# Summing neighbours ahead of the linear layer in a two-layer graph and mixture-of-experts kernel

**Trace summary.** One profiled execution on the slowest core, in us unless ns is written; L12 is line 12 of the kernel. 1 busy time (PEld: TensorE's weight loads), 2 busy tenths in 40 slices (PEclk: granted clock), 3 DMA queues, 4 the chain that ended last, 5 costly groups with the idle time before them and its releaser, 6 DMA issues. The chain is left out here.

```text
span 2021.4 us, 45751 instructions
## 1 busy us (share of the span) xinstructions
PE 1912.3 (95%) x13735; PEld 1771.5 (88%) x13736; DVE 1431.6 (71%) x4731; ACT 1250.3 (62%) x2745; POOL 801.6 (40%) x800
## 2 busy tenths in 40 slices
PE   4899999999999999999999999996699999999997
PEld 3799999899899989989989999984599999999997
DVE  5788888788788888878878888867755555433332
ACT  3576666676666766667666666653366666555554
POOL 2111233233333233332332323325344444677777
PEclk8899999999999999999999999986799999999999
DMA  4300112111121112111121111103443444677775
GB/s 125 64 22 22 44 50 79 44 43 43 50 79 43 44 44 74 54 44 43 46 78 49 43 43 58 39 22 131 123 131 123 126 125 138 130 127 129 123 127 72
DMA packets 125295, 151.36 MB, mean 75 GB/s; under 512 B 17904, under 2 KB 112667, under 8 KB 125085
## 3 DMA queue, kind: packets, MB, share of 16 engines
q1 hardware_dynamic: 84902, 79.92, 14.9%
q0 software_dynamic: 38784, 67.82, 14.0%
q10 hardware_dynamic: 1402, 1.08, 0.2%
HBM read 76.69 MB, written 74.15 MB: 75 GB/s over the span
## 5 line engine op out<-in xcount | busy, mean ns | idle before, releaser
L1287 POOL TENSOR_TENSOR rs<-vp,minus_half 128x4 f32<-128x4 f32 (+1 forms) x128 | 170.3, 1330 | 874.4 <-DVE vp L811 511.7
L1304 POOL DMA_INDIRECT routed<-pay,idx x248 | 245.5, 990 | 87.4 <-issue 87.1
L1335 POOL DMA_INDIRECT out<-ysb,isel x136 | 211.3, 1554 | 68.7 <-issue 51.1
L1240 DVE TENSOR_TENSOR hTl<-bank,hTh 128x512 fp32r<-128x512 f32 x136 | 94.1, 692 | 200.5 <-ACT hTh L720 200.5
L720 ACT ACTIVATE hTh<-bank 128x512 fp32r<-128x512 f32 x136 | 81.2, 597 | 220.4 <-PE bank L1604 220.4
L1332 POOL DMA_INDIRECT out<-ysb,isel x136 | 133.9, 984 | 171.4 <-DVE ysb L1250 148.6
L802 DVE BATCH_NORM_STATS2 st<-x 128x6 f32<-128x256 f32 x512 | 179.1, 413 | 20.9 <-issue 15.5
L1363 PE MATMUL bank<-xThB,w0h 128*128 128x512 f32 x384 | 182.7, 476 | 0.0
L1364 PE MATMUL bank<-xTlB,w0h 128*128 128x512 f32 x384 | 169.6, 442 | 0.0
L1365 PE MATMUL bank<-xThB,w0l 128*128 128x512 f32 x384 | 169.1, 440 | 0.0
L517 ACT ACTIVATE hh<-bank 128x512 fp32r<-128x512 f32 x192 | 115.1, 601 | 86.6 <-PE bank L1365 86.4
(11 more groups left out here) (263 smaller groups left out, 6710.0 us busy)
## 6 DMA issues: line engine op xcount, KB each, us to landing
g<-routed SPq DMA_DIRECT2D x272, 130.5 KB, 2.4
adj<-in_adj SPq DMA_DIRECT2D x31, 512.0 KB, 5.5
x<-in_x SPq DMA_DIRECT2D x31, 512.0 KB, 4.3
out<-ysb,isel POOLq DMA_INDIRECT x272, 3.5
routed<-cst SPq DMA_DIRECT2D x32, 130.5 KB
routed<-pay,idx POOLq DMA_INDIRECT x256, 4.3
w1l<-in_w SPq DMA_DIRECT2D x16, 256.0 KB, 5.4
adj<-in_adj ACTq DMA_DIRECT2D x1, 512.0 KB
```

Source lines behind the costliest of these rows:

```text
L1287: G.tensor_tensor(rs[q][:, 0:cols], vp[q][:, 0:cols], minus_half[:, 0:cols], ALU.pow).then_inc(pow_ready[q], 1)
L1304: G.indirect_dma_start(out=routed[i], out_offset=bass.IndirectOffsetOnAxis(ap=idx[s][:, i, t:t + 1], axis=0), in_=pay[s][:, t, :], in_offs ...
L1335: G.indirect_dma_start(out=out, out_offset=at, in_=ysb[q][:, i, :], in_offset=None, bounds_check=TOK - 1, oob_is_err=False, compute_op=ALU ...
```

**Old kernel.**

- time, median of 3 runs: 2023.14 us (2022.98 to 2023.43)
- the profiled execution's own time, its span: 2023.23 us, 2021.4 us
- TensorE busy in the span: 1912.3 us (95%)
- VectorE, ScalarE, GpSimd busy: 1431.6 (71%), 1250.3 (62%), 801.6 us (40%)
- first stage: to about 1290 us of the span, 32 pairs
- second stage, 1290 to 1990 us: TensorE busy 653.56 of 700 us

**Task.**

```python
def _L0_gnn_ref(node_features, adj_matrix, W, b):
    degree = jnp.sum(adj_matrix, axis=-1)
    d_inv_sqrt = jnp.power(degree, -0.5)          # 0 where infinite
    norm_adj = adj_matrix * d_inv_sqrt[:, :, None] * d_inv_sqrt[:, None, :]
    transformed = jnp.einsum('bnf,of->bno', node_features, W) + b
    return jax.nn.relu(jnp.einsum('bnm,bmo->bno', norm_adj, transformed))

# _L1_gnn_ref: the same with A + I, (degree + 1e-8) ** -0.5 and a row mask
x = x + _L0_gnn_ref(_layernorm(x), adj, W0, b0)
x = x + _L0_ffn_ref(_layernorm(x), ...)   # shared MLP + 2 of 4 experts by router logits
x = x + _L1_gnn_ref(_layernorm(x), adj, nodemask, W1, b1)
x = x + _L1_ffn_ref(_layernorm(x), ...)   # tokens + 2 of 8 experts, GELU
```

**Modification.** The convolution multiplies the split normalized rows by the turned adjacency first (`aggregate`, jobs `Z0`, `Z1`), which gives the sum already turned, and then by the weight (`linear`, jobs `M0`, `M1`). The turns `xT0` and `xT2` leave the list. The normalized rows are scaled in the normalization itself, with factors that GpSimd forms, and split from SBUF (`rows_split`, `rows_low`). The self loops are added to the stored adjacency by GpSimd between the two layers (`add_loops`). The order of jobs in all four `step` functions is changed: TensorE begins with the router logits `RL` and the turn `xT1`, `POS` comes behind two expert products, and the next pair's degrees, normalization and split come later.

```diff
+            def rows_split(n, q, src, dst):
+
+                act.wait_ge(xn_ready[q], val(n, 1, 1))
+                nc.scalar.activation(dst[:, :, :].rearrange("p a b -> p (a b)"), src[:, :, :].rearrange("p a b -> p (a b)"), ACT.Copy).then_inc(rows_hi[q], 1)
...
             def norm(n, q, src, dst):
 
                 act.wait_ge(rstd_ready[q], val(n, 1, 1))
+                factor, shift = (rows_sc[q][:, 0:T], rows_sc[q][:, T:2 * T]) if q in rows_sc else (rs[q][:, 0:T], rs[q][:, 12:16])
                 for t in range(T):
-                    ins = nc.scalar.activation(dst[:, t, 0:D], src[:, t, :], ACT.Identity, scale=rs[q][:, t:t + 1], bias=rs[q][:, 12 + t:13 + t])
+                    ins = nc.scalar.activation(dst[:, t, 0:D], src[:, t, :], ACT.Identity, scale=factor[:, t:t + 1], bias=shift[:, t:t + 1])
...
                 if k[1] == 0 and k[2] == 0:
                     act.wait_ge(x_loaded[0], 16)
                     norm(a, "0", x[0], xnA)
+                    rows_split(a, "0", xnA, xhA)
                     split_high(0)
-                    lead_rows(a)
                     lead_adj(a)
-                if A:
-                    act.wait_ge(scale_ready, val(a, 1, 1))
-                    high_scaled("T0g0", a, ThA, 0, dsc[slot(a)][:, 0, :])
+                flat = lambda t, q: t[:, q, :, :].rearrange("p a b -> p (a b)")
                 if B:
...
                 if A:
-                    high_scaled("T0g1", a, ThA, 1, dsc[slot(a)][:, 0, :])
+                    for q in range(2):
+                        high(f"Z0g{q}", a, flat(ZhA, q))
                 if C_:
                     norm(c, "2", x[slot(c)], xnY)
+                    rows_split(c, "2", xnY, xhY)
+                if B or E_:
+                    act.wait_ge(shift_ready, val(b, 1, 1))
+                    nc.scalar.activation(ch["ex"][:, :, :], ch["key"][:, :, :], ACT.Exp).then_inc(exp_ready, 1)
+                if B:
+                    for m in range(2):
+                        high(f"S1m{m}", b, hh[:, m, :], ACT.Relu)
                 if D_:
                     if d[1] != 0 or d[2] >= RING:
                         act.wait_ge(scattered[slot(d)], scatter_value(d))
                     norm(d, "3", x[slot(d)], pay[slot(d)])
                 if B or E_:
-                    act.wait_ge(shift_ready, val(b, 1, 1))
-                    nc.scalar.activation(ch["ex"][:, :, :], ch["key"][:, :, :], ACT.Exp).then_inc(exp_ready, 1)
-                if B:
-                    for m in range(2):
-                        high(f"S1m{m}", b, hh[:, m, :], ACT.Relu)
-                if starts(k):
-                    degrees(nxt)
-                if B or E_:
                     act.wait_ge(diff_ready, val(b, 1, 1))
                     nc.scalar.activation(ch["pr"][:, 0:T, :], ch["w"][:, 0:T, :], ACT.Exp).then_inc(exp2_ready, 1)
-                if C_:
-                    for i in range(KD):
-                        high_lifted(f"xT2k{i}", c, xThY[:, i, :])
                 if A:
+                    act.wait_ge(scale_ready, val(a, 1, 1))
                     for q in range(2):
                         conv_out("M0", a, q, dsc[slot(a)][:, 0, :])
...
                 if C_:
                     for q in range(2):
-                        high_scaled(f"T1g{q}", c, ThY, q, dsc[slot(c)][:, 1, :])
+                        high(f"Z1g{q}", c, flat(ZhY, q))
                 if D_:
                     router_in(d, 0)
                 if B:
                     high("E1e2", b, hh[:, 0, :], ACT.Relu)
+                if starts(k):
+                    degrees(nxt)
+                if B:
...
-                if starts(k):
-                    norm(nxt, "0", x[slot(nxt)], xnA)
                 if B:
...
-                if C_:
-                    conv_out("M1", c, 1, dsc[slot(c)][:, 2, :])
...
-                if starts(k):
-                    lead_rows(nxt)
                 if A:
                     if k[1] == 0 and k[2] == 0:
                         act.wait_ge(w_ready, 7)
                     norm(a, "1", x[slot(a)], xnB)
                 if starts(k):
                     lead_adj(nxt)
+                    norm(nxt, "0", x[slot(nxt)], xnA)
+                    rows_split(nxt, "0", xnA, xhA)
+                if C_:
+                    conv_out("M1", c, 1, dsc[slot(c)][:, 2, :])
 
...
+            def rows_low(n, q, src, hi, dst):
+
+                dve.wait_ge(rows_hi[q], val(n, 1, 1))
+                flat = lambda t: t[:, :, :].rearrange("p a b -> p (a b)")
+                V.tensor_tensor(flat(dst), flat(src), flat(hi).bitcast(fp32), ALU.subtract).then_inc(rows_lo[q], 1)
...
             def scales(n):
                 dve.wait_ge(rstd_ready["0"], val(n, 1, 1))
                 s = slot(n)
-                V.tensor_tensor(dsc[s][:, 0, :], rs["0"][:, 4:8], nz[:, :], ALU.mult)
                 V.tensor_copy(dsc[s][:, 1, :], rs["0"][:, 8:12])
                 V.tensor_tensor(dsc[s][:, 2, :], rs["0"][:, 8:12], mask_cols[:, rows_of(n, T, T)], ALU.mult).then_inc(scale_ready, 1)
...
                 if k[1] == 0 and k[2] == 0:
-                    lead_rows(a)
+                    rows_low(a, "0", xnA, xhA, xlA)
                     lead_adj(a)
+                if B:
+                    for i in range(KD):
+                        low_lifted(f"xT1k{i}", b, xTlB[:, i, :], xThB[:, i, :].bitcast(fp32))
                 if C_:
                     stats(c, "2", x[slot(c)])
-                if B:
-                    for i in range(KD):
-                        low_lifted(f"xT1k{i}", b, xTlB[:, i, :], xThB[:, i, :].bitcast(fp32))
                 if D_:
                     summed(d, "M1")
                     stats(d, "3", x[slot(d)])
                 if A:
-                    low_scaled("T0g0", a, TlA, ThA, 0, dsc[slot(a)][:, 0, :])
+                    low("Z0g0", a, flat(ZlA, 0), flat(ZhA, 0).bitcast(fp32))
                 go()
                 go()
                 if A:
-                    low_scaled("T0g1", a, TlA, ThA, 1, dsc[slot(a)][:, 0, :])
+                    low("Z0g1", a, flat(ZlA, 1), flat(ZhA, 1).bitcast(fp32))
                 go()
                 go()
                 go()
+                go()
+                go()
+                if B:
+                    low("S1m0", b, hl[:, 0, :], hh[:, 0, :].bitcast(fp32), ALU.max)
+                go()
+                if B:
+                    low("S1m1", b, hl[:, 1, :], hh[:, 1, :].bitcast(fp32), ALU.max)
                 if D_:
                     row_scales(d)
-                go()
-                go()
-                if B:
-                    low("S1m0", b, hl[:, 0, :], hh[:, 0, :].bitcast(fp32), ALU.max)
-                go()
-                if B:
-                    low("S1m1", b, hl[:, 1, :], hh[:, 1, :].bitcast(fp32), ALU.max)
-                for i in range(KD):
-                    if C_:
-                        low_lifted(f"xT2k{i}", c, xTlY[:, i, :], xThY[:, i, :].bitcast(fp32))
+                if C_:
+                    rows_low(c, "2", xnY, xhY, xlY)
                 for mark in chain:
                     if mark == "gates":
...
                 for q in range(2):
                     if C_:
-                        low_scaled(f"T1g{q}", c, TlY, ThY, q, dsc[slot(c)][:, 1, :])
-                if starts(k):
-                    dve.wait_ge(x_loaded[slot(nxt)], x_value(nxt))
-                    stats(nxt, "0", x[slot(nxt)])
-                    degree_factors(nxt)
+                        low(f"Z1g{q}", c, flat(ZlY, q), flat(ZhY, q).bitcast(fp32))
+                if A:
+                    summed(a, "M0")
+                    stats(a, "1", x[slot(a)])
...
                         low(f"E1e{2 + i}", b, hl[:, i, :], hh[:, i, :].bitcast(fp32), ALU.max)
-                if A:
-                    summed(a, "M0")
-                    stats(a, "1", x[slot(a)])
-                if C_:
-                    residual(c, "M1", 0)
+                if starts(k):
+                    dve.wait_ge(x_loaded[slot(nxt)], x_value(nxt))
+                    stats(nxt, "0", x[slot(nxt)])
+                    degree_factors(nxt)
                 if B:
                     for i in range(2):
...
                 if C_:
-                    residual(c, "M1", 1)
+                    residual(c, "M1", 0)
...
-                if starts(k):
-                    lead_rows(nxt)
                 if B:
                     gated_sum(b, 0)
                 if starts(k):
+                    lead_adj(nxt)
+                if B:
+                    gated_sum(b, 1)
+                if starts(k):
                     scales(nxt)
-                    lead_adj(nxt)
-                if B:
-                    gated_sum(b, 1)
+                    rows_low(nxt, "0", xnA, xhA, xlA)
+                if C_:
+                    residual(c, "M1", 1)
+                if B:
                     for q in range(2):
                         dve.wait_ge(bank_free[BANK[f"O1g{q}"]], val(b, USES[BANK[f"O1g{q}"]], USE[f"O1g{q}"] + 1))
```

(173 more changed lines are left out.)

**Effect.** Run time went down by 3.9%.

The changed kernel takes 1943.19 us (1943.01 to 1944.07, four runs) against 2023.06 us of the kernel before beside it: ratio 0.9611, 95% interval 0.9594 to 0.9627, 80 us faster. The profiled execution took 1943.31 us, its span is 1941.5 us. The first expert product of the second stage (tile `gTh`) starts at 1441.4 us of the old span and at 1360.7 of the new one, 80.7 us earlier, and what follows takes as long as before (580.0 and 580.8 us): the gain lies in the first stage, whose last, draining steps run on past 1290 us.

A forecast was written before the change was run, and what follows sets the result against it. The prediction took TensorE to bound the first stage, busy 985 of 1000 us. Removed work 83 us plus clock 25 us minus new waits 20 us gave 88 us: 2023 - 88 = 1935 us, range 1895 to 1985.

The forecast's parts named there:

- the clock's term: First stage, TensorE: a full product between the tiny router and gate products gives back up to 1.4 us a step; half counted, 25 us.
- the term of the new waits: First stage, TensorE: later split rows and an expert's split pushed back cost near 0.6 us a step, 20 us.
- The removed work: TensorE's step: sixteen transposes (1.64 us) and eight identity products (0.95 us) leave, 2.6 us a step, 83 us over 32 pairs.
- The low half of the new rows: Next pair's split rows come last on ScalarE and VectorE; part of the near 0.6 us of new waits a step.
- The degree sums that push back an expert's split: First-stage step: degree sums delay an expert's split; part of the near 0.6 us of new waits a step.
- GpSimd has room: First stage, GpSimd busy 315 of 1000 us: it can take four additions of 512 columns and some small ones.
- VectorE gets no heavier: VectorE's step: four splits of 0.69 us leave, two subtractions enter, eight half-bank splits become four whole ones; no added load.
- The subtraction of 1024 columns: VectorE: two such subtractions come in each step, estimated at 1.2 us each.
- The slower side: Chain from degrees to subtraction reaches TensorE 4 us late each step, outweighing 2.6 us saved: 2068 us; slower given 0.08.

**Why the prediction was right, and which of its terms were off.**

The forecast was 1935 us in a range of 1895 to 1985, and 1943 us was measured. The main cause of the 80 us is that sixteen transposes and eight identity products a step left the list of TensorE, the engine that bounded the first stage (985 of 1000 us busy): they held 2.57 us of a step that became 2.84 us shorter. That the forecast came within 8 us is in part luck: the clock's term was 13 us too small and the term of the new waits 14 us too small, and the two errors cancel.

The share of each term is read between the same two steps of both traces, from the 4th to the 28th run of gate products (173.05 to 1173.04 us of the old span, 173.09 to 1104.99 of the new one). One step took 41.67 us before and 38.83 after. Counted from start to start, the transposes and identity products held 2.57 us of it, all other products came to hold 1.45 us less, and TensorE's listed waits grew by 1.18 us, from 0.47 to 1.64.

- *The removed work, forecast at 83 us.* It was sized right: 2.57 us over 32 pairs are 82 us. Made twice in the old kernel, the transposes cost 52 us (2074.1 against 2022.3 us) and the identity products 25 us (2047.7), together 77 us, of which some 20 can be the clock's, since half-rate time rose from 103 to 123 us in each of the two runs. The rival, that VectorE and ScalarE gained by their shorter lists and TensorE had gaps, allowed less than 25 us for both. The removal without the new order of jobs was not run.
- *The clock, forecast at 25 us.* Half of 1.4 us a step over 32 pairs is 22 us; the sum had 25. By the clock records the term was larger: time at half rate fell from 103 to 27 us, which is 38 us of TensorE's time. The reason given was that two runs of tiny products, for the router's and the gates' logits, stood together ahead of the half-rate ones. It held in part: with the router logits moved to the head of the step in the old kernel, and nothing else, half-rate time fell from 103 to 24 us. But with the positions (`POS`) moved behind two expert products as well it was 72 us again, the products behind the gates at half rate, so what settles the clock stays open. And neither order gained time: 2023.8 us against 2022.3 beside it, and 2021.7 against 2022.7. With the logits first TensorE's products held 1.02 us less of a step and its waits grew by 1.03 us, for VectorE's choices of the experts and for the turned rows' low half. So the step that failed is to count the clock as a gain of its own.
- *New waits, forecast at 20 us.* They were under-sized. TensorE's listed waits rose from 11.8 to 42.1 us in a thousand, 30 us, so about 34 us over some 1,120 us of full steps. By this count the clock's 38 us and these 34 us nearly cancel. Whether the clock's return in the new kernel is worth anything by itself was not tried.
- *Where the waits stand.* The low half of the new rows, which comes last on VectorE, was named and is there, 0.6 us ahead of the aggregation. The degree sums that push back an expert's split were named too, and no such wait appears. The longer one, about 1 us ahead of the first expert product, was not foreseen: it waits for a bank that is free once VectorE has split off the low half of the shared layer, and that split stands behind seven pieces of the chain of small operations that chooses the experts.
- *"GpSimd has room" missed.* GpSimd itself has it, 528 of 1000 us busy. But its four additions of 1.28 us hold VectorE up, which was put at nothing: a product of four columns takes 1.24 us instead of 0.155, right ahead of the subtraction that TensorE waits for. Without the additions the kernel took 1926.4 us, 17 us less; moved to a stretch where VectorE has several small operations, they made it 2072.0 us, 129 us more, of which up to 39 can be the clock's.
- *VectorE gets no heavier.* Right, the stall included: 829 and 883 us busy in a thousand are 34.5 us of the old step and 34.3 of the new one. The subtraction of 1024 columns, estimated at 1.2 us from a row of 512, measured 1.21 to 1.22 us.

The slower side, a late chain that costs 4 us a step, did not come: the two waits make 1.6 us where both stand.

**What to carry to other kernels.**

Where one engine is full, what leaves its list counts by the distance of starts, and doubling it in the old kernel prices it before anything is rebuilt, as far as the clock stays the same. A clock that came back gave no time here where another engine was waited for in the same stretch, so look there for the chain that will end last next. And work that is moved to an idle GpSimd is priced by what VectorE does at that moment (17 us in one place of this kernel, 129 us more in another), not by GpSimd's room.

**What the runs showed of the hardware.**

While GpSimd adds 512 columns from SBUF to SBUF (1.27 to 1.30 us), several small VectorE operations on SBUF stand until the addition ends: 1.24 instead of 0.155 us for a product of four columns, 2.77 instead of 0.19 us for one of 32 columns that waited out two additions. An addition of a constant to four columns (a `TENSOR_SCALAR`, 1.21 instead of 0.16 us) and a cast of eight (1.01 instead of 0.17) stood too. Others ran beside the additions and took no longer than elsewhere: reductions of 32 columns to four at 0.17 us, and VectorE's sums and splits of 512 columns with one operand in PSUM at 0.67 to 0.69 us.

The Trainium skill's page "SBUF — State Buffer", section "Who interferes with whom", says that a VectorE instruction with two SBUF inputs contends with a GpSimd instruction that reads SBUF, and that the loser stands still for the whole instruction. That both products stood agrees with it. The same section of the Trainium skill's page gives the ports to whichever is issued first; the product of 32 columns is recorded as started 0.22 us before the first addition and still lost, so by the recorded starts this run differs.
